# One input load split in two and one weight load moved to another engine's queue, in a fused FFN-attention-FFN layer

### Which function is being tuned?

```python
x = x + 0.5 * ffn(layernorm(x))
x = x + attention(layernorm(x))      # 16 heads, low-rank queries and keys, causal
x = x + 0.5 * ffn(layernorm(x))

def ffn(x):                          # x: (rows, 256)
    logits = repeat(sigmoid(x @ router_W.T), 2) + biases        # 64 experts of rank 1
    top_v, top_i = top_k(logits, 8)
    gating = scatter(top_v, top_i) / sum(top_v) * 8
    return x @ base_W.T + 2 * ((x @ A.T) * gating) @ B.T
```

### What was edited?

The load of x becomes two loads, one per tile (128 KB each, before one of 256 KB), each with a semaphore of its own. The load of the identity, which was second in SyncE's queue, stands between the two. The load of the routing weights (96 KB), which was third there, is now issued by ScalarE, ahead of its wait for GpSimd's constants and of its two small loads. The statistics of tile t wait for their own half of x. SyncE's queue so begins x tile 0, identity, x tile 1, base weights; it was x, identity, routing weights, base weights. Nothing else is moved; the order of stages on each engine is the same.

```diff
-        x_loaded, gains_loaded = sem("x_loaded"), sem("gains_loaded")
+        x_loaded, gains_loaded = [sem(f"x_loaded{t}") for t in range(NT)], sem("gains_loaded")
...
-            load(x_sb[:], x, x_loaded)
+            load(x_sb[:, 0], x[:, 0], x_loaded[0])
             load(consts[:, 0:C_MASK], consts_in[:, 0:C_MASK], ident_loaded)
-            load(fw[:, :, 0:RA], ffn_w[:, :, 0:RA], route_w_loaded)
+            load(x_sb[:, 1], x[:, 1], x_loaded[1])
             load(fw[:, :, RA:FW], ffn_w[:, :, RA:FW], base_w_loaded)
             load(qkv_wt[:], qkv_w, qkv_w_loaded)
...
+            act.dma_start(fw[:, :, 0:RA], ffn_w[:, :, 0:RA]).then_inc(route_w_loaded, 16)
             act.wait_ge(pool_consts, 3)
             nc.scalar.activation(table_warm[:], nhalf[:], ACT.Exp)
             act.dma_start(gains[:], gains_in).then_inc(gains_loaded, 16)
...
                 if stage == "norm_f":
-                    norm("f", t, i, x_sb, x_loaded, 16)
+                    norm("f", t, i, x_sb, x_loaded[t], 16)
```

### What did one profiled run look like?

The page is one execution under the profiler, slowest core; times in us unless marked ns, Lnnn a source line. Parts: engine busy times, 40 slices in busy tenths (PEclk is TensorE's granted clock), DMA queues, the critical chain, the costliest instruction groups (busy, mean ns, idle before and its releaser), DMA issues.

```text
span 77.0 us, 1860 instructions; the slowest of 8 cores (75.6 to 77.0 us)
## 1 busy us (share of the span) xinstructions
PE 70.2 (91%) x610; PEld 58.9 (76%) x610; DVE 56.2 (73%) x230; ACT 47.1 (61%) x141; POOL 26.6 (35%) x52
## 2 busy tenths in 40 slices
PE   4986698999989899999999999999999999987970
PEld 4975574867767786795999887798999999867950
DVE  0070876955999949746979999999999393278880
ACT  6104202189596636689889999699599854532200
POOL 5055000379996496654703091120000000055000
DMA  0858999999999610000000000000000000000004
GB/s 6 231 87 231 283 272 323 301 339 353 380 325 285 281 43 0 9 4 0 0 0 4 0 0 9 0 0 4 0 0 9 0 0 0 0 0 9 0 0 136
DMA packets 2793, 7.56 MB, mean 98 GB/s; under 512 B 544, under 2 KB 1376, under 8 KB 2400
## 3 DMA queue, kind: packets, MB, share of 16 engines
q1 hardware_dynamic: 2560, 7.31, 30.8%
q10 hardware_dynamic: 224, 0.13, 0.6%
HBM read 7.18 MB, written 0.26 MB: 97 GB/s over the span
## 4 chain that ended last, share of the span: by engine, by line
PE 81%; DMA 8%; SPq 2%; DVE 2%; ACT 2%; issue 2%; DVEq 0%
PE bank L830 16%; PE bank L976 13%; PE bank L1006 12%; DMA fw<-in_ffn_w 8%; PE bank L1037 8%; PE bank L1052 5%; PE bank L861 5%; PE bank L957 5%; PE bank L942 4%; PE bank L914 3%; PE bank L1055 2%; PE bank L891 2%; SPq L301 2%; PE bank L849 1%; PE bank L837 1%
## 5 line engine op out<-in xcount | busy, mean ns | idle before, releaser
L469 ACT ACTIVATE qb_nope<-qb_nope,low 128x128 f32<-128x128 f32 (+1 forms) x32 | 14.3, 453 | 0.3 <-DVE low L737 0.3
L737 DVE CUSTOM_DVE_ANT_0 qb_nope<-bank,consts 128x128 f32<-128x128 f32 (+1 forms) x32 | 9.8, 350 | 0.5 <-issue 0.5
L372 POOL TENSOR_TENSOR qnat<-qr 128x256 f32<-128x256 f32 x8 | 6.2, 777 | 7.9 <-DVE qr L726 7.9
L478 ACT COPY probT<-bank 128x512 f32<-128x512 f32 x12 | 7.0, 586 | 2.9 <-PE bank L830 2.9
L752 DVE TENSOR_TENSOR qb_nope<-qb_nope,inv 128x512 f32<-128x512 f32 x12 | 8.6, 717 | 0.2
L368 POOL TENSOR_TENSOR qr<-qnat,consts 128x256 f32<-128x256 f32 x8 | 6.6, 821 | 5.9 <-ACT qnat L452 5.9
L452 ACT ACTIVATE qnat<-bank,rms 128x512 f32<-128x512 f32 x8 | 5.5, 685 | 3.3 <-PE bank L976 3.3
L830 PE MATMUL bank<-consts,qb_nope 128*128 128x128 f32 x48 | 7.4, 277 | 0.0
L976 PE MATMUL bank<-wq_hi,qlT 128*128 128x512 f32 x16 | 7.0, 436 | 0.3 <-DVE qlT L681 0.3
L339 POOL TENSOR_SCALAR b_var<-b_mv 128x1 f32<-128x1 f32 x2 | 0.4, 220 | 17.7 <-DVE b_mv L567 17.7
L1037 PE MATMUL bank<-probT,kc 128*64 128x128 f32 x96 | 6.5, 278 | 0.0
(11 more groups left out here) (161 smaller groups left out, 185.4 us busy)
## 6 DMA issues: line engine op xcount, KB each, us to landing
wo_t<-in_wo_t SPq DMA_DIRECT2D x2, 1024.0 KB, 19.8
rotary_raw<-in_rotary SPq DMA_DIRECT2D x1, 1024.0 KB, 12.0
qb_nope<-in_qb_nope SPq DMA_DIRECT2D x2, 384.0 KB, 10.2
qb_nope<-in_qb_nope SPq DMA_DIRECT2D x1, 768.0 KB, 13.7
wk_raw<-in_wk SPq DMA_DIRECT2D x1, 512.0 KB, 9.1
wv_raw<-in_wv SPq DMA_DIRECT2D x1, 512.0 KB, 15.5
qkv_wt<-in_qkv_w SPq DMA_DIRECT2D x1, 320.0 KB, 6.4
x_sb<-in_x SPq DMA_DIRECT2D x1, 256.0 KB, 3.0
```

Source lines behind the costliest of these rows:

```text
L372: nc.gpsimd.tensor_tensor(qnat[:, n % QBUF, :, KL:KD], qr1[:, n % 2], qr2[:, n % 2], ALU.add).then_inc(rot_ready, 1)
L469: last = nc.scalar.activation(prob[:, n % BUF, part], neg[:, n % BUF, part], ACT.Exp, scale=-1.0, bias=low[:, t, h:h + 1], accum_out=den[: ...
L478: nc.scalar.copy(probT[:, n % BUF, :], probT_ps[:]).then_inc(probT_ready, 1)
L737: last = nc.vector.tensor_tensor_reduce(neg[:, n % BUF, part], score_ps[n % 2][:, part], mask[:, S - width:S], 1.0, BIG, ALU.add, ALU.min, ...
```

### How long did it take before?

| what | value |
|---|---|
| measured time, median of 3 runs | 79.08 us (78.75 to 80.47) |
| the profiled execution's own time | 79.07 us |
| span of its slowest core (core 6) | 77.0 us (75.6 to 77.0 over the cores) |
| granted TensorE clock, all cores | 1.000 |
| busy share of the span: PE, PEld, DVE, ACT, POOL | 91%, 76%, 73%, 61%, 35% |
| chain that ended last, by engine | PE 81%, DMA 8%, SPq 2%, DVE 2%, ACT 2%, issue 2% |
| bytes moved by DMA | 7.56 MB, nearly all before 28 us |
| share of the DMA engines and GB/s, 2 to 4, 4 to 6, 6 to 8, 8 to 10 us | 0.82, 0.60, 0.92, 0.97; 220, 102, 250, 285 |
| TensorE's waits for `fw` from 0 to 45 us | 0.6 us (L849, routing), 0.7 us (L861, base) |

### What was expected?

The prediction took the front to be bound by loads, through the base weights, then nearly all TensorE. Base weights 0.5 us earlier, less some 0.1 lost at wk, leaves 0.4: 79.08 - 0.4 = 78.7 us, range 78.0 to 79.4.

### Did it help?

Run time went up by 3.5%.

The changed kernel takes 81.94 us (median of 4 runs, 81.7 to 82.5) against 79.07 us: 1.035 times the time before, 95% interval 1.029 to 1.041. It is slower by 2.9 us. Ratios compare runs in which neither die of the chip was slowed as a whole, so they can differ a little from the quotient of the medians. The span of the slowest core in the profiled run grew from 77.0 to 79.9 us; seven of the eight cores are slower than the slowest one of before, the eighth (core 5) is level with it, and the mean of the eight spans grew from 76.3 to 78.3 us.

What follows compares the result with a forecast made beforehand.

Steps and rivals of the forecast that it cites:

- the landing of the second half: Load of x tile 1: issued at about 1.6 us, taking x's 3.0 us, it lands near 4.7 us.
- that stretch as room that the change could fill: DMA engines from 4 to 6 us: only 0.60 busy, so the stretch can fill.
- the way to the other side: Second half of x lands near 5.3 us, later stages 0.5 us later: 79.6 us; slower by over 2% given 0.02.
- The base weights 0.5 us earlier: Base weights' load: same bytes ahead, SyncE issues it some 0.2 us sooner, landing only about 0.5 us earlier.
- The chain began in the loads: Kernel front: bound by loads through the base weights' transfer, issued at 2.30 us, landed 6.35 us later; then nearly all TensorE.
- the routing weights did come early enough: Routing weights' load: starts about 1 us earlier on another queue; routing matmuls had waited for it until 6.84 us.
- both shifts did wait for tile 1: Both shifts stand behind tile 1's statistics, so routing moves from 6.84 to about 6.6 us rather than 5.9.
- wk did bind: First absorb stage, at 13.36 us: wk lands at 13.2 us, so gain beyond 0.2 us needs it earlier; some 0.1 lost.
- the gated values, ready at 11.28 us: Gated values: only about 0.2 us earlier; 0.5 us ahead of their transposes, so up to 0.7 us can pass.

### Why was the prediction wrong?

The prediction was 78.7 us, in a range from 78.0 to 79.4, and a small gain. The kernel took 81.94 us.

**Main cause.** TensorE ran its routing and base matmuls at half clock, since the change let it stand idle before its first transposes. The second half of x, now third in SyncE's queue, landed at 5.74 us (median over cores) where all of x had landed at 3.58; both tiles' shifts stand behind its statistics, so TensorE, out of filler work, waited 1.3 to 2.6 us where it had waited 0.3 us at most. On six of the eight cores routing and base matmuls then ran wholly or partly at about 1.2 GHz: base took 2.3 to 3.65 us instead of 1.9 to 2.0. On four of them the clock had been full and fell (core 0: full from 4.1 us, half from 7.5 to 10.9). On the other two, the slowest core among them, it hadn't been full yet when the idle time came, and then came late: all of core 3's fillers took 421 ns, against 275 at full clock, and its matmuls stayed at half clock until 13.3 us, where in the kernel before every core was at full speed by 6.7 us. With four fillers added to the changed kernel and no load touched, routing and base ran at full clock on all cores and the kernel took 79.62 us: the clock is worth 2.3 of the 2.9 us, and the late half without it the other 0.6, each give or take some 0.7 us by the intervals. The slowest core's matmuls say the same: routing took 1.90 us and not 1.13, base 3.65 and not 1.99, 2.4 us together. The reverse agrees: with four fillers taken from the kernel before, its loads as they were, it took 81.24 us, 2.2 us more. Over the eight spans the mean falls from 78.3 to 77.3 us with the fillers, against 76.3 before, so for a mean core the clock is half of the loss; the kernel's time is that of its slowest core, and there the clock weighs more.

**The step that failed first: the landing of the second half.** The prediction took the 3.0 us of the first transfer in the queue, added them to the third's issue at 1.6 us and had 4.7 us. The third takes longer, and the DMA issues of the trace before had the numbers (KB, us from issue to landing):

```profile
fw<-in_ffn_w SPq DMA_DIRECT2D x1, 96.0 KB, 5.2
...
consts<-in_consts SPq DMA_DIRECT2D x1, 64.0 KB, 3.2
```

The first is the third load of the queue, the routing weights, the other the second, the identity. x tile 1 then took 4.1 us on the slowest core and was used at 5.79. Neither the neighbour on ScalarE's queue nor the row size holds it back: with the routing weights back on SyncE the half still landed at 5.82 us (81.48 us in all, ratio 1.028), and with the half ahead of the identity, and so issued at 1.17 us instead of 1.64, it landed at 4.50 us and the kernel was as fast as before (ratio 1.000, 0.995 to 1.006). Whether its place in the queue counts or the moment of its issue isn't shown: on ScalarE's queue the second load, issued at 1.50 us, landed at 5.39 us. What makes these loads slow stays open. On two cores nothing else filled their DMA engines: with the split alone these moved 17 and 24 GB/s from 3 to 4 us, while the half stood issued. In the kernel before, from 4 to 6 us, the slowest core's DMA engines were only 0.60 busy and moved 102 GB/s, against 250 in the next 2 us. The prediction read that stretch as room that the change could fill. In the changed kernel the mean over cores is still near 90 GB/s from 4 to 5 us, and x tile 1 stands in it.

**The step that was missing: what an idle TensorE costs.** The prediction named the way to the other side rightly, a late second half, though not its reason (the routing weights beside x), and priced it at 79.6 us by pushing each stage back by the same 0.5 us. That is about what the late half cost once the clock was kept, 79.62 us. It never asked how long TensorE would idle, and so put the clock at nothing. The kernel before has eighteen filler matmuls that end at 5.1 us on its slowest core, 0.26 us before the first transposes; whatever x is later than that is idle time. It also has no margin: its fillers start at half speed, 421 ns each, and four cores (0 to 3) still ran the first of their transposes at that speed. The Trainium skill, in "TensorE: Matmul & The Clock Gate", section "What's actually happening", says that the throttled clock is the default and activity releases it. This case's trace agrees: every core of the kernel before started at half speed, and reached full speed only 4.8 to 6.7 us into the span, with TensorE at work from 1.05 us on. The length of the idle time alone doesn't decide: core 7 of the changed kernel idled 1.96 us and ran on at full clock, core 2 idled 1.52 us and ran at half, which it hadn't left before.

**The base weights 0.5 us earlier: not so.** In the change they landed at 7.96 us against 7.75, in spite of an issue 0.15 us earlier, and with the move of the routing weights alone at 8.03, in spite of an issue 0.7 us earlier. That move alone cost 1.1% (79.96 us, ratio 1.004 to 1.018): routing's wait of 0.6 us went, the base matmuls waited up to 1.5 us, and wk landed at 13.17 us instead of 12.32. The Trainium skill, in "DMA: Bandwidth & Descriptors", section "Issuing engines are not separate DMA queues", says that DMAs of the scalar, sync and gpsimd engines run on the same 16 DMA engines and interleave, so that issuing from several saves only the issue itself. The trace agrees: 0.7 us of issue saved, no load behind it earlier.

**What was right.** The chain began in the loads; the routing weights did come early enough (3.65 us against 6.32); both shifts did wait for tile 1, so the early tile 0 (2.89 us against 3.58) was worth nothing; and wk did bind where TensorE was early enough to meet it, as four cores showed when only the routing weights were moved. In the change itself wk was never waited for, as TensorE came 2.8 us later. One reading was loose, and nothing of the outcome rests on it: the gated values, ready at 11.28 us, which the prediction put 0.5 us ahead of their transposes, are so by the chain (11.76 us), but only 0.3 us ahead by the timeline (11.60 us).

### What carries over to other kernels?

Price a load by a load that was issued at that place and moment before, not by the time of the first: here a third load of 64 to 128 KB landed 2.5 to 2.9 us after the first in each of four orders. Splitting a transfer helps only if something runs on the first part alone; here the next stage needed both parts, and the last part is what counts.

When a change can make TensorE wait near filler work, compare the new wait with where the filler ends, and see from the fillers' own durations whether they had brought the clock up by then. Here nothing was lost at 0.3 us of idle time; at 1.3 to 2.6 us six cores of eight ran the next matmuls at half clock and the slowest core lost over 2 us. When that is suspected, add or remove fillers with nothing else changed; one run separates the clock from the wait.

### What did the runs show of the hardware that was not expected?

- A granted clock that reads 1.000 isn't proof of full clock: in the changed kernel core 3 reads 1.00 while its base matmuls of 128x256 took 634 ns against 379 ns later in the same run, and with fewer fillers all cores read 1.000 while core 0's base matmuls took 3.67 us in all against 1.95 before. The clock records of core 3 begin only at 13.3 us, which is when its matmuls reach full speed, and core 0 with fewer fillers has none; the reading is 1.00 where there is no record. The duration of one matmul shape, early and late, is the safer reading.
- An idle time can take the full clock back or keep it from coming. In the changed kernel four cores, at full clock from 4.1 to 4.9 us, fell back to half from 7.5 to 8.4 us on, after 1.75 to 2.56 us of idle time; cores 2 and 3, whose fillers had all run at half speed, got the full clock only at 10.5 and 13.3 us after 1.5 and 1.6 us, and in the order with x tile 1 ahead of the identity two such cores got it at 9.9 and 9.5 us after 0.68 and 0.77 us. On the other side, idle times of 1.30 and 1.96 us (cores 5 and 7) cost no clock. What decides between such cores isn't shown.
- With the split alone the DMA engines of the slowest core moved 33 and 14 GB/s in the half microseconds from 3 to 4 us, between 233 GB/s before and 152 after, with seven loads issued by 3 us. No run shows why.
